# A graph network on eight cores: adjacencies loaded ahead of w1, sixteen warm-ups, and two products taken as plain fp32

## The diff under test

The first adjacency, the mask and the two bias columns are one load, `first`, issued after the first two pairs of x; adjacency 1 follows it, ahead of w1. The warm-up has 16 products. x1 is one fp32 product per graph on the adjacency and the undivided s3; agg is one fp32 product per graph on a copy of the adjacency whose rows are multiplied by the mask (made by ScalarE) and on h itself. The high and low parts of the adjacency, of s3 and of the masked h are gone. The first o1, s2 and s3 wait for a weight's high part, and for its low part only ahead of the pass that reads it. All orders are written anew.

```diff
 SP_ORDER = """
-x:0 x:1 weight:w1 adj:0 columns:0 adj:1 weight:w2 x:2 qk:0 adj:2 x:3 b3:0 weight:wv adj:3 qk:1 weight:w3
+x:0 x:1 first:0 adj:1 weight:w1 weight:w2 x:2 adj:2 weight:w3 x:3 adj:3 qk:0 qk:1 b3:0 weight:wv
 """
 PE_ORDER = """
-warm:6 zT:0/0 zT:1/1 o1:0/2 o1:1/3 m:0/4 s2:0/5 zT:2/6 o2:0/7 s2:1/0 o1:2/1 o2:1/2 zT:3/3 s3:0/5 s2:2/6 o1:3/0 x1:0/7
-m:1 o2:2/1 s3:1/3 s2:3/2 x1:1/5 s3:2/0 h2T:0/6 o2:3/7 x1:2/1 t:0/3 s3:3/4 h2T:1/5 agg:0/2 x1:3/0 agg:1/6 v:0/7 v:1/1
-h2T:2/4 t:1/2 t:2/0 agg:2/5 h2T:3/6 turn_w:0/4 agg:3/3 t:3/2 turn_p:0/4 v:2/6 v:3/5 turn_w:1/3 v:4/0 v:5/4 turn_p:1/7
-v:6/2 v:7/1
+warm:16 zT:0/0 zT:1/1 o1:0/2 o1:1/3 s2:0/4 s2:1/5 o2:0/6 zT:2/7 m:0/0 zT:3/1 o1:2/2 o2:1/3 m:1 o1:3/4 s3:0/6 s2:2/5
+x1:0/7 o2:2/1 s3:1/3 s2:3/2 x1:1/6 h2T:0/0 s3:2/4 o2:3/5 x1:2/7 t:0/1 s3:3/3 v:0/6 h2T:1/2 x1:3/4 agg:0/0 agg:1/5
+h2T:2/7 t:1/3 t:2/4 h2T:3/2 turn_w:0/0 agg:2/5 agg:3/1 t:3/7 turn_p:0/3 v:1/2 v:2/5 turn_w:1/0 v:3/1 v:4/4 turn_p:1/3
+v:5/6 v:6/7 v:7/2
 """
 ACT_ORDER = """
-h:0 h:1 zT_hi:0 zT_hi:1 o1:0 o1:1 h:2 s2:0 zT_hi:2 s2:1 o2:0 h:3 o1:2 zT_hi:3 s3_hi:0 o2:1 o1:3 s2:2 m_hi:0 o2:2
-s3_hi:1 h2:0 s2:3 s3_hi:2 h2T_hi:0 o2:3 h2:1 h2m_hi:0 h2m_hi:1 s3_hi:3 agg:0 h2T_hi:1 h2:2 h2m_hi:2 agg:1 h2T_hi:2
-h2:3 h2m_hi:3 h2T_hi:3 exp:0 agg:2 agg:3 p_col:0 scale_v:0 exp:1 p_col:1
+h:0 h:1 zT_hi:0 zT_hi:1 o1:0 o1:1 h:2 s2:0 o2:0 h:3 zT_hi:2 s2:1 zT_hi:3 aTm:0 aTm:1 m_hi:0 o2:1 o1:2 s3:0 o1:3 s2:2
+o2:2 s3:1 h2:0 h2T_hi:0 s2:3 s3:2 o2:3 h2:1 s3:3 aTm:2 h2T_hi:1 h2:2 agg:0 h2T_hi:2 agg:1 h2:3 aTm:3 h2T_hi:3 agg:2
+exp:0 agg:3 p_col:0 scale_v:0 exp:1 p_col:1
 """
 DVE_ORDER = """
-stats1:0 aggr1:0 stats1:1 aggr1:1 shift1:0 w_hi:w1 shift1:1 zT_lo:0 w_hi:w2 zT_lo:1 stats1:2 aT_hi:0 aggr1:2 o1_hi:0
-o1_lo:0 shift1:2 o1_hi:1 o1_lo:1 stats1:3 aggr1:3 w_hi:w3 aT_hi:1 zT_lo:2 aT_hi:2 shift1:3 w_hi:wv o2_hi:0 o1_hi:2
-zT_lo:3 o1_lo:2 o2_hi:1 s3_lo:0 x1:0 stats2:0 o1_hi:3 aggr2:0 o1_lo:3 o2_hi:2 s3_lo:1 m_lo:0 shift2:0 aT_hi:3 x1:1
-stats2:1 aggr2:1 s3_lo:2 h2T_lo:0 shift2:1 o2_hi:3 x1:2 stats2:2 aggr2:2 h2m_lo:0 shift2:2 s3_lo:3 h2m_lo:1 x1:3
-h2T_lo:1 stats2:3 aggr2:3 h2m_lo:2 shift2:3 h2T_lo:2 weigh:0 weigh:1 h2m_lo:3 least:0 h2T_lo:3 inverse:0 weigh:2
-weigh:3 least:1 inverse:1 out:1 out:2 out:3
+stats1:0 aggr1:0 stats1:1 aggr1:1 shift1:0 shift1:1 w_hi:w1 zT_lo:0 w_hi:w2 zT_lo:1 stats1:2 aggr1:2 o1_hi:0 o1_lo:0
+shift1:2 o1_hi:1 o1_lo:1 stats1:3 aggr1:3 shift1:3 w_hi:wv zT_lo:2 o2_hi:0 w_hi:w3 zT_lo:3 o1_hi:2 o1_lo:2 m_lo:0
+o1_hi:3 o2_hi:1 x1:0 stats2:0 aggr2:0 o1_lo:3 shift2:0 o2_hi:2 x1:1 stats2:1 aggr2:1 h2T_lo:0 o2_hi:3 x1:2 shift2:1
+stats2:2 aggr2:2 shift2:2 x1:3 h2T_lo:1 stats2:3 aggr2:3 weigh:0 shift2:3 h2T_lo:2 weigh:1 h2T_lo:3 least:0 weigh:2
+inverse:0 weigh:3 least:1 inverse:1 out:1 out:2 out:3
 """
 POOL_ORDER = """
-pow1:0 pow1:1 w_lo:w1 w_lo:w2 pow1:2 add_b3:0 add_b3:1 pow1:3 w_lo:w3 o2_lo:0 add_b3:2 aT_lo:0 aT_lo:1 o2_lo:1 w_lo:wv
-pow2:0 minus_mask:0 aT_lo:2 o2_lo:2 add_b3:3 aT_lo:3 pow2:1 o2_lo:3 pow2:2 pow2:3 add_v:0
+pow1:0 pow1:1 w_lo:w1 w_lo:w2 pow1:2 pow1:3 minus_mask:0 add_b3:0 add_b3:1 o2_lo:0 w_lo:w3 add_b3:2 o2_lo:1 pow2:0
+o2_lo:2 add_b3:3 w_lo:wv pow2:1 o2_lo:3 pow2:2 pow2:3 add_v:0
 """
 
 
...
-        columns = sb("columns", [P, B + 2 * C])
+        first = sb("first", [P, GB * P + B + 2 * C])
+        columns = first[:, GB * P:]
         mask_col = columns[:, 0:B]
         b1_col = columns[:, B:B + C]
...
-        aT = per_pair("aT", [P, GB, P])
-        aT_hi = per_pair("aT_hi", [P, GB, P], F32R)
-        aT_lo = per_pair("aT_lo", [P, GB, P], F32R)
+        aT = [first[:, 0:GB * P].rearrange("p (g n) -> p g n", g=GB)] + [sb(f"aT{p}", [P, GB, P]) for p in range(1, PAIRS)]
+        aT_masked = per_pair("aT_masked", [P, GB, P])
...
+            def load_first(_):
+                sp.dma_start(first[:], first_in).then_inc(adj_loaded[0], 16)
+
             def load_adj(p):
-                sp.dma_start(aT[p][:], adjT[p]).then_inc(adj_loaded[p], 16)
+                sp.dma_start(aT[p][:], adjT[p - 1]).then_inc(adj_loaded[p], 16)
 
...
-            def s3_high(p):
+            def s3_whole(p):
                 act.wait_ge(s3_done, p + 1)
-                nc.scalar.activation(node_hi[p][:], by_graph("s3", p), ACT.Copy).then_inc(s3_hi_made, 1)
-
-            def h2m_high(p):
-                act.wait_ge(h2_made, GB * (p + 1))
+                nc.scalar.activation(s3[p][:], by_graph("s3", p), ACT.Copy).then_inc(s3_made, 1)
+
+            def mask_adj(p):
+                if p == 0:
+                    act.wait_ge(adj_loaded[0], 16)
+                act.wait_ge(adj_loaded[p], 16)
                 for g in range(GB):
                     n = p * GB + g
-                    last = nc.scalar.activation(node_hi[p][:, g], h[p][:, g], ACT.Copy, scale=mask_col[:, n:n + 1])
-                last.then_inc(h2m_hi_made, 1)
+                    last = nc.scalar.activation(aT_masked[p][:, g], aT[p][:, g], ACT.Copy, scale=mask_col[:, n:n + 1])
+                last.then_inc(aT_masked_made, 1)
 
...
             def product_o1(p):
                 if p == 0:
-                    pe.wait_ge(weight_lo_made["w1"], 1)
+                    pe.wait_ge(weight_hi_made["w1"], 1)
                 pe.wait_ge(zT_hi_made, p + 1)
                 take_bank("o1", p)
                 terms = [(by_chunk("o1", p)[:, k], chunk(hi["w1"][:, c], k), chunk(lo["w1"][:, c], k), feat_hi[p][:, c], feat_lo[p][:, c])
                          for k in range(C) for c in range(C)]
-                passes(terms, ("high", "left"), first=True)
-                pe.wait_ge(zT_lo_made, p + 1)
-                passes(terms, ("right",), final=True).then_inc(o1_done, 1)
+                passes(terms, ("high",), first=True)
+                if p == 0:
+                    pe.wait_ge(weight_lo_made["w1"], 1)
+                    pe.wait_ge(zT_lo_made, p + 1)
+                    passes(terms, ("left", "right"), final=True).then_inc(o1_done, 1)
+                else:
+                    passes(terms, ("left",))
+                    pe.wait_ge(zT_lo_made, p + 1)
+                    passes(terms, ("right",), final=True).then_inc(o1_done, 1)
 
...
                 if p == 0:
-                    pe.wait_ge(weight_lo_made["w2"], 1)
+                    pe.wait_ge(weight_hi_made["w2"], 1)
                 pe.wait_ge(o1_hi_made, p + 1)
                 take_bank("s2", p)
                 terms = by_weight("s2", p, 0, "w2") + by_weight("s2", p, 1, "w2")
-                passes(terms, ("high", "right"), first=True)
+                passes(terms, ("high",), first=True)
+                if p == 0:
+                    pe.wait_ge(weight_lo_made["w2"], 1)
+                passes(terms, ("right",))
...
             def product_x1(p):
-                pe.wait_ge(aT_lo_made, p + 1)
-                pe.wait_ge(s3_hi_made, p + 1)
+                pe.wait_ge(s3_made, p + 1)
                 take_bank("x1", p)
-                passes(by_adj("x1", p), ("high", "left"), first=True)
-                pe.wait_ge(s3_lo_made, p + 1)
-                passes(by_adj("x1", p), ("right",), final=True).then_inc(x1_done, 1)
+                for g in range(GB):
+                    last = nc.tensor.matmul(by_graph("x1", p)[:, g], aT[p][:, g], s3[p][:, g], start=True, stop=True)
+                last.then_inc(x1_done, 1)
 
...
             def product_agg(p):
-                pe.wait_ge(h2m_hi_made, p + 1)
+                pe.wait_ge(aT_masked_made, p + 1)
+                pe.wait_ge(h2_made, GB * (p + 1))
                 take_bank("agg", p)
-                passes(by_adj("agg", p), ("high", "left"), first=True)
-                pe.wait_ge(h2m_lo_made, p + 1)
-                passes(by_adj("agg", p), ("right",), final=True).then_inc(agg_done, 1)
+                for g in range(GB):
+                    last = nc.tensor.matmul(by_graph("agg", p)[:, g], aT_masked[p][:, g], h[p][:, g], start=True, stop=True)
+                last.then_inc(agg_done, 1)
 
```

More of the change, by code:

```diff
@@ L80, in banks_of, with gnn_kernel @@
     return banks
-def gnn_kernel(nc, x, adjT, cols, qkT, weights, b3, out):
+def gnn_kernel(nc, x, first_in, adjT, qkT, weights, b3, out):
     PAIRS, N, _, F = x.shape
@@ L132, in gnn_kernel @@
         s2 = per_pair("s2", [P, GB, F])
-        node_hi = per_pair("node_hi", [P, GB, F], F32R)
-        node_lo = per_pair("node_lo", [P, GB, F], F32R)
+        s3 = per_pair("s3", [P, GB, F])
         agg = per_pair("agg", [P, GB, F])
@@ L172, in gnn_kernel @@
         weight_loaded = sems("weight_loaded", WEIGHTS)
-        columns_loaded = sem("columns_loaded")
         b3_loaded = sem("b3_loaded")
@@ L188, in gnn_kernel @@
         b3_added = sem("b3_added")
-        aT_hi_made, aT_lo_made = sem("aT_hi_made"), sem("aT_lo_made")
+        aT_masked_made = sem("aT_masked_made")
         zT_done, zT_hi_made, zT_lo_made = sem("zT_done"), sem("zT_hi_made"), sem("zT_lo_made")
@@ L193, in gnn_kernel @@
```

(52 more changed lines are left out.)

## The program it belongs to

```python
h = jnp.maximum(_layernorm(x, axis=-1), 0.0)
x = x + _L0_gnn_ref(h, adj, W1, b1, W2, b2, W3, b3)
h = jnp.maximum(_layernorm(x, axis=-1), 0.0)
x = x + _L1_gnn_ref(h, adj, nodemask, Wqk, Wv)
...
# _L0_gnn_ref: three layers, relu after the first two; each is
support = jnp.einsum('bnf,fh->bnh', x, W)
return jnp.einsum('bnm,bmh->bnh', adj, support) + b
...
# _L1_gnn_ref
q, k = jnp.split(X @ Wqk, 2, axis=-1)
v = X @ Wv
k_m = k * mask[:, :, None]
agg = jnp.einsum('bij,bjd->bid', adj, k_m)
w = inv_scale * mask * jnp.einsum('bid,bid->bi', q, agg)
L = jax.nn.softmax(w, axis=1)[:, :, None] * v
```

## Where the time went without the edit

| what | value |
|---|---|
| time, median of 3 (lowest to highest) | 63.63 us (63.46 to 64.03) |
| profiled execution: time | 63.4 us |
| profiled execution: span of the slowest core (core 3) | 61.6 us |
| spans of the other cores | 58.8 to 60.3 us |
| TensorE busy | 53.5 us (87%) |
| VectorE, ScalarE, GpSimd busy | 42.5, 32.9, 27.6 us |
| TensorE busy in 4 to 8 us | 0.56 of 4.00 us |
| TensorE busy in 8 to 14 us | 6.00 of 6.00 us |
| TensorE busy in 14 to 20 us | 5.32 of 6.00 us |
| TensorE busy in 20 to 58 us | 37.96 of 38.00 us |
| TensorE idle for the first adjacency | 3.5 us |

### Profiler output for the unedited kernel

The page is one execution under the profiler, slowest core; times in us unless marked ns, Lnnn a source line. Parts: engine busy times, 40 slices in busy tenths (PEclk is TensorE's granted clock), DMA queues, the critical chain, the costliest instruction groups (busy, mean ns, idle before and its releaser), DMA issues.

```text
span 61.6 us, 1110 instructions; the slowest of 8 cores (58.8 to 61.6 us)
## 1 busy us (share of the span) xinstructions
PE 53.5 (87%) x388; PEld 49.5 (80%) x388; DVE 42.5 (69%) x122; ACT 32.9 (53%) x70; POOL 27.6 (45%) x33
## 2 busy tenths in 40 slices
PE   2950199999879999999999999999999999999920
PEld 0300199999659999999989997999999999999910
DVE  1059303594999972377497799898999897945950
ACT  5300863306437269752756259898699767462100
POOL 4004570619910944997947999376003100025000
PEclk9999999999999999999999999999999999999999
DMA  0796999982000000000000000000000000000484
GB/s 0 225 269 145 252 245 287 295 305 106 4 0 0 11 0 0 0 0 0 5 0 0 0 0 0 0 16 0 0 0 0 0 0 0 11 0 0 188 342 151
DMA packets 3029, 4.40 MB, mean 71 GB/s; under 512 B 464, under 2 KB 1360, under 8 KB 3024
## 3 DMA queue, kind: packets, MB, share of 16 engines
q1 hardware_dynamic: 3024, 4.33, 23.6%
HBM read 3.28 MB, written 1.05 MB: 70 GB/s over the span
## 4 chain that ended last, share of the span: by engine, by line
PE 77%; DMA 9%; DVE 6%; SPq 2%; ACT 1%; issue 1%; ACTq 0%
PE psum L522 55%; PE psum L553 9%; DMA aT<-in_adjT 9%; PE psum L591 6%; PE psum L619 3%; DVE feat_lo L428 3%; DVE feat_hi L424 2%; PE psum L542 1%; ACT feat L320 1%; SPq L212 1%; PE psum L663 1%; DVE x_pair L486 1%; SPq L221 1%; PE psum L657 0%; ACTq L318 0%
## 5 line engine op out<-in xcount | busy, mean ns | idle before, releaser
L304 ACT ACTIVATE h<-x_pair,shift,rstd 128x256 f32<-128x256 f32 x16 | 8.8, 598 | 8.6 <-DVE shift L411 8.6
L270 POOL TENSOR_TENSOR rstd<-ve,minus_half 128x2 f32<-128x2 f32 x8 | 6.4, 802 | 14.0 <-DVE ve L406 13.9
L553 PEld LDWEIGHTS psum<-aT,h 128*128 128x128 f32 x32 | 5.4, 261 | 4.7 <-DMA aT<-in_adjT 4.4
L553 PE MATMUL psum<-aT,h 128*128 128x128 f32 x32 | 6.0, 355 | 3.6 <-DMA aT<-in_adjT 3.5
L522 PE MATMUL psum<-w_hi,feat_hi 128*128 128x256 f32 x32 | 8.3, 292 | 0.2 <-DVE feat_hi L424 0.2
L522 PE MATMUL psum<-w_lo,feat_hi 128*128 128x256 f32 x32 | 8.0, 282 | 0.0
L396 DVE BATCH_NORM_STATS2 stats<-x_pair 128x6 f32<-128x256 f32 x16 | 6.0, 416 | 2.7 <-DMA x_pair<-in_x 2.6
L286 POOL TENSOR_TENSOR feat_lo<-feat,feat_hi 128x512 fp32r<-128x512 f32 x4 | 5.2, 1290 | 3.5 <-DVE feat_hi L432 3.5
L522 PEld LDWEIGHTS psum<-w_hi,feat_hi 128*128 128x128 f32 x32 | 6.1, 191 | 0.6 <-issue 0.6
L522 PEld LDWEIGHTS psum<-w_lo,feat_hi 128*128 128x128 f32 x32 | 6.1, 191 | 0.0
L277 POOL TENSOR_TENSOR x_pair<-x_pair,b_all 128x512 f32<-128x512 f32 x4 | 5.7, 1425 | 0.0
(11 more groups left out here) (75 smaller groups left out, 147.4 us busy)
## 6 DMA issues: line engine op xcount, KB each, us to landing
x_pair<-in_x SPq DMA_DIRECT2D x4, 256.0 KB, 4.7
w_raw<-in_w SPq DMA_DIRECT2D x3, 256.0 KB, 5.6
out<-x_pair SPq DMA_DIRECT2D x3, 256.0 KB, 2.0
aT<-in_adjT SPq DMA_DIRECT2D x4, 128.0 KB, 6.1
qk<-in_qkT SPq DMA_DIRECT2D x2, 256.0 KB, 7.2
wv_raw<-in_wv SPq DMA_DIRECT2D x1, 256.0 KB, 7.7
out<-x_pair SPq DMA_DIRECT2D x2, 128.0 KB, 1.9
b_all<-in_b SPq DMA_DIRECT2D x1, 128.0 KB, 7.8
```

What stands on the lines that cost most here:

```text
L270: pool.tensor_tensor(rstd[p][:], ve[p][:], minus_half[:], ALU.pow).then_inc(rstd_made[layer], 1)
L304: nc.scalar.activation(dst[p][:, g], x_pair[p][:, g], ACT.Relu, bias=shift[p][:, g:g + 1], scale=rstd[p][:, g:g + 1]).then_inc(made, 1)
L553: last = nc.tensor.matmul(by_chunk("zT", p)[:, c, g], chunk(h[p][:, g], c), aT[p][:, g], start=True, stop=True)
```

## Measured

Change in run time: -3.9%.

| what | before | after |
|---|---|---|
| time, median of 4 (lowest to highest) | 63.55 us (62.95 to 64.03) | 60.94 us (60.45 to 61.29) |
| profiled execution: time | 63.4 us | 61.29 us |
| profiled execution: span of the slowest core | 61.6 us (core 3) | 59.5 us (core 4) |
| spans of all cores | 58.8 to 61.6 us | 57.8 to 59.5 us |
| TensorE busy | 53.5 us (87%) | 54.8 us (92%) |

The changed kernel is faster: the ratio is 0.961, with a 95% interval of 0.951 to 0.972.

What follows compares the result with a forecast made beforehand. TensorE was taken to bind the kernel from 20 to 58 us, and before that the start and clock of its first products. Sum: 63.6 - 2.9 + 0.6 + 1.2 - 0.6 = 61.9 us, range 60.7 to 63.2.

Steps and rivals of the forecast that it cites:

- warm-ups that keep TensorE's clock up: In the head: sixteen warm-ups fill the time up to 8.0 us at most, so zT runs at 2.4 GHz.
- zT of both graph pairs, TensorE's first real products, ends near 9.3 us: In the head: pair 1 no longer waits behind the cast of w1; zT ends near 9.3 instead of 11.2 us.
- w1 lands 1 us later, near 8.0 us, and the first o1 ends near 10.8 us, 2.9 us sooner: In the head: w1's cast and low part end near 9.8 us, the first o1 near 10.8 instead of 13.76 us.
- The chain from o1 to s2 has less work to hide behind and gives 0.6 us back: After the first o1: only one o1 of 1.4 us, without the product m, hides the chain; about 0.6 us lost.
- Less of VectorE's stretched cast of the first o1 (1.38 us) gives 0.6 us: In the head: less work on other engines may spare some of the stretched 1.38 us cast, taken at 0.6 us gained.
- The eight fp32 products cost 1.2 us, and the work taken from the other engines is worth nothing behind the head: x1 and agg on full TensorE: 0.87 against 0.72 us each, 1.2 us more; other engines' lost work off the path after 20 us.
- The load order: Loads in the head: pair 1 no longer waits behind the cast of w1, while w1 lands about 1 us later.

## Review

### Why the prediction was right, and where it was off

The forecast was 61.9 us, and 60.94 us was measured: the direction and the range were right, the sum was 1.0 us too high. The mechanism was the one foreseen, warm-ups that keep TensorE's clock up; most terms of the sum were mis-sized.

The main cause of the gain is the clock of TensorE in the head. With 6 warm-ups and all else as changed, the kernel takes 62.86 us against 60.94: 1.9 us of the gain of 2.6. Adding 10 warm-ups to the kernel with only the products changed takes it from 1.009 to 0.969 of the time before (64.14 and 61.51 us). With 6, TensorE stands idle from 3.9 to about 7 us and then runs zT and part of o1 at 0.21 to 0.24 us a record, the level of 1.2 GHz; with 16 it runs zT at 0.11 us, the level of 2.4 GHz. The Trainium skill, page "TensorE: Matmul & The Clock Gate", Part 1 (the HAM clock gate), has it that "the default state is throttled, and activity releases the throttle"; the trace agrees, by the spacing of 0.24 us after the idle stretch and 0.11 us after the longer warm-up.

- **zT of both graph pairs, TensorE's first real products, ends near 9.3 us.** It did: 9.27 us on the slowest core. There the sixteen warm-ups held zT back by some 0.5 us (it began at 7.49 us, the data of pair 0 were there at about 6.9, half way through the four operations that took ScalarE 2.07 us from 5.89), which cost nothing, as w1 came at 9.12 us there.
- **w1 lands 1 us later, near 8.0 us, and the first o1 ends near 10.8 us, 2.9 us sooner.** The landing was right for seven cores, the gain mis-sized. The cast of w1 began at 7.3 to 8.1 us on seven cores and at 9.15 us on the slowest, and ScalarE took up the first o1 at 10.5 to 11.3 us and there at 12.30 us. Before it was 12.3 to 13.85 us; I had sized the term on the slowest core alone, where the clock also rose last (record spacing fell to 0.12 us after 12.5 us, on four other cores by 10.9 us). From slowest core to slowest core the term is 13.85 - 12.30 = 1.55 us, and between the medians of the eight cores (12.67 and 11.12 us) it is the same.
- **The chain from o1 to s2 has less work to hide behind and gives 0.6 us back.** It didn't: TensorE stood for 0.11 us there.
- **Less of VectorE's stretched cast of the first o1 (1.38 us) gives 0.6 us.** Too little. With the same work counted (zT of pair 2 and m added, the s2 of pair 1 taken off), the changed kernel reaches the end of the first o2 at 17.74 + 0.89 + 0.87 - 1.43 = 18.07 us, against 20.68 us: 2.6 us sooner, of which 1.05 us lie between the first o1 and there. In this stretch the two splits of the first o1 took 1.38 and 1.66 us before and take 0.43 and 0.69 now. The prediction had no cause for the stretch; they ran beside GpSimd's adds of b3. With these adds moved later in the kernel before, the splits took 0.43 and 0.69 us on all cores, the same stretch of the slowest core 5.85 instead of 6.83 us, and the kernel 62.67 us against 63.5. The Trainium skill's page "SBUF — State Buffer", section "Who interferes with whom", has VectorE and GpSimd share one pair of ports under an exclusive lock; the trace agrees, in that an operation on 2 values per lane took 1.24 us beside such an add and 0.16 us without.
- **The eight fp32 products cost 1.2 us, and the work taken from the other engines is worth nothing behind the head.** Mis-sized, and the second half missed. With their place on TensorE filled by fp32r passes, the two products themselves left out, the changed kernel was 1.0 to 1.1 us faster by the times and ratios and 0.89 us by the trace, 0.11 us a product and not 0.15; with the products changed alone it is the same 0.11 us (0.86 against 0.75 for six passes, not 0.72). And the engines they relieve gave part of it back: with the products changed alone the kernel took 64.14 us against 63.6, only 0.5 us more, as the four o2 of its slowest core, two of which had taken 0.99 and 1.16 us for products of 0.89, took 0.37 us less.
- **The load order** was counted on both sides of the sum, earlier adjacency against later w1, and is neutral in the time: with w1 first again the changed kernel took 61.01 us.

By the slowest cores of the two profiled executions the change is worth 2.6 us up to that o2 and costs 0.55 us after it (39.16 + 1.43 - 1.76 = 38.83 against 38.28 us), 2.05 us in all. The forecast had 2.9 us of gain in the head (2.9 less 0.6 plus 0.6) and 1.2 us of cost behind it. That its head came so near is in part luck: the gain at the first o1 was put 1.35 us too high, the cost of the chain from o1 to s2 0.6 us too high and the gain of the splits 0.45 us too low. The median times differ by 2.6 us and not by 2.05; the profiled execution of the changed kernel is the slowest of its four, and where the other 0.5 us lie is not shown. Whether the new orders bring the 0.5 us between 61.51 and 61.01 us stays open, as the intervals overlap.

### What to carry to other kernels

A matmul-bound kernel whose first data come late should keep TensorE busy until they land or nearly so: ten more products on zeros gave 1.9 to 2.5 us of 64, though they ended 0.5 us late on one core, while six products followed by 3 us of idleness left zT at the low level. A short gap did no harm: with w1 loaded first, TensorE stood idle for 1.4 us behind the sixteen warm-ups and zT still took 0.12 us a record. A product of three fp32r passes is only 0.11 to 0.13 us in 0.87 cheaper than a plain fp32 one here, so the splits it needs are worth their price only where TensorE is full and the other engines aren't in its way; taken alone, the plain products cost this kernel 0.5 us. With eight cores and the time of the slowest, look for what differs between cores: an operation of GpSimd that lands on a critical one of VectorE makes it about 1 us longer on the cores where they meet.

### What the runs showed of the hardware

- The granted clock of the profile reads 1.00 in stretches in which the records come at half the rate: with 6 warm-ups, core 6 read 1.00 from 7 to 12.5 us with zT at 0.23 us a record, while core 0 read 0.59 in 7 to 10 us. A reading of 1.00 was no sign of the full rate there; the spacing of the records was.
- When the clock rises differs between cores of one execution: in the kernel before, with zT starting at 6.9 to 7.6 us on every core, the spacing was 0.12 us by 10.9 us on four cores and only after 12.5 us on another. With sixteen warm-ups zT ran at 0.11 to 0.12 us a record on all eight cores of the profiled execution.
- With sixteen warm-ups the cores of one execution end closer together. With only the products changed the spans of the eight cores spread over 2.1 to 3.0 us in ten executions with 6 warm-ups and over 1.1 to 1.9 us in four with 16; in the changed kernel over 1.3 to 2.2 us in four with 6 and over 0.6 to 1.7 us in four with 16. In thirteen of the kernel before they spread over 1.7 to 3.1 us.
